# ACT takes the high half of x, the normalising of a group's rows and the rows' numbers; POOL stores two results before and two after the low half of x

### What does this kernel compute?

```python
x = x + gnn(layernorm(x), adj)      # conv1 (1 tap), conv2 (17 taps), exp(-dist) * adj, GRU
y = layernorm(x)                    # (x - mean) / sqrt(var + eps)
e = argmax(y @ router_w.T + router_b)               # one expert of 32 for each row
x = x + relu(relu(y @ W1[e] + b1[e]) @ W2[e] + b2[e])
```

### What does the change do?

- ACT writes `xnT_hi` from the same PSUM bank as `xnT`, right behind it; before, DVE made it from `xnT` after its addition for `xc_t`.
- ACT makes `t_yn` of the groups picked in the steps, at the end of its step; late groups stay on DVE. A row now carries -mean/std (`R_SHIFT`) and not -mean, made by one more POOL multiply a step.
- The row numbers are kept as floats in `row` and raised by ACT each step; DVE's addition and copy of them are gone.
- POOL stores two results ahead of `xnT_lo` and two behind it.
- PE counts the experts of quad q-1 ahead of `gate_n_h`'s product and not behind it.

```diff
@@ -29,7 +29,7 @@
 TOP = (1 << 20) - 1
 
 
-R_X, R_NEGM, R_RSTD, R_ID, ROW = 0, D, D + 1, D + 2, D + 4
+R_X, R_SHIFT, R_RSTD, R_ID, ROW = 0, D, D + 1, D + 2, D + 4
 
 NO_TOKEN = 1 << 20
 
@@ -231,7 +231,7 @@
         slot_e = sb("slot_e", [128, QG, EXPERTS])
         slot_f = sb("slot_f", [128, QG])
         slot = sb("slot", [128, 2, QG], i32)
-        token = sb("token", [128, QG])
+        step_on = sb("step_on", [128, 1])
 
         offered = sb("offered", [128, EXPERTS, TG])
         whole = sb("whole", [128, EXPERTS, TG])
@@ -500,17 +500,21 @@
                     link(pool.tensor_copy(dst, part))
 
                 numbers(rank[:], [[-1, EXPERTS]], EXPERTS, 0)
-                numbers(token[:], [[NODES, QG]], -TOK, 1)
+                link(pool.memset(row[:, :, :, R_ID + 1:ROW], 0.0))
+                for a in range(2):
+                    numbers(row[:, a, :, R_ID], [[NODES, QG]], (a - 2) * TOK, 1)
+                link(pool.memset(step_on[:], 2.0 * TOK))
 
                 numbers(place[:], [[-1, EXPERTS]], TOP - TILE_UNIT, 0)
                 numbers(next_tile[:], [[-1, EXPERTS]], TOP - TILE_UNIT, 0)
                 numbers(four_tiles[:].rearrange("p e j -> p (e j)"), [[0, EXPERTS], [-TILE_UNIT, TG]], 0, 0)
-                link(pool.memset(row[:, :, :, R_ID:ROW], 0.0))
                 link(pool.memset(t_hid[HID:HID + 1, :, :], 1.0))
                 pool.sem_inc(state_zero, 1)
 
             def scatter_rows(q):
 
+                wait_quad(pool, ids_ok, q)
+                wait_quad(pool, ln2_shift, q)
                 pass_quad(pool, slots_ok, q, pool_passed)
                 for g in range(QG):
                     pool.indirect_dma_start(
@@ -519,10 +523,10 @@
                         in_=row[:, q.par, g, :], in_offset=None, bounds_check=RING_ROWS - 1,
                         oob_is_err=False).then_inc(scattered[q.par], 16)
 
-            def scatter_results(n):
+            def scatter_results(n, tiles=range(TG)):
 
                 pass_quad(pool, t_out_ok, n, pool_passed)
-                for t in range(TG):
+                for t in tiles:
                     pool.indirect_dma_start(
                         out=out_rows[:, :],
                         out_offset=bass.IndirectOffsetOnAxis(ap=ids[:, n.par, t:t + 1].bitcast(u32), axis=0),
@@ -548,13 +552,19 @@
                     wait_quad(pool, ln2_nv, back)
                     pool.tensor_tensor(row[:, back.par, :, R_RSTD], veps[:, 2 + back.par, :], minus_half[:], ALU.pow
                                        ).then_inc(ln2_rstd, 1)
+                    wait_quad(pool, ln2_rstd, back)
+                    pool.tensor_tensor(row[:, back.par, :, R_SHIFT], row[:, back.par, :, R_SHIFT],
+                                       row[:, back.par, :, R_RSTD], ALU.mult).then_inc(ln2_shift, 1)
                 n = pick_at(q, 3)
                 if n.exists():
-                    scatter_results(n)
+                    scatter_results(n, range(0, 2))
                 if front.exists():
                     wait_quad(pool, xnT_hi_ok, front)
                     pool.tensor_tensor(xnT_lo[:, p, :], xnT[:, p, :], f(xnT_hi[:, p, :]), ALU.subtract
                                        ).then_inc(xnT_lo_ok, 1)
+                if n.exists():
+                    scatter_results(n, range(2, TG))
+                if front.exists():
                     wait_quad(pool, odd_hi_ok, front)
                     pool.tensor_tensor(h1_lo[:, p, ODD, :, PAD // 2:PAD // 2 + HALF],
                                        odd_nodes(h1[:, p, :, PAD:PAD + NODES]),
@@ -616,6 +626,16 @@
             act.wait_ge(template, 1)
 
             act.dma_start(tiles_v[RING - 1, EXPERTS - 1], fill_row).then_inc(filled, 16)
+
+            def normalize_rows(n):
+
+                rows = rows_of(n, False)
+                wait_rows(act, n, False)
+                wait_quad(act, t_turned, n + (-2))
+                for t in range(TG):
+                    last = act.activation(t_yn[:, n.par, t, :], rows[:, t, R_X:R_X + D], ACT.Identity,
+                                          bias=rows[:, t, R_SHIFT:R_SHIFT + 1], scale=rows[:, t, R_RSTD:R_RSTD + 1])
+                last.then_inc(t_yn_ok, 1)
 
             def turn_rows(n, source):
 
@@ -661,10 +681,18 @@
                     act.activation(x_keep[:, p, :, :], x_nat[:, p, :, :], ACT.Copy).then_inc(x_kept, 1)
                     wait_quad(act, xnT_done, front)
                     wait_quad(act, gru_d, front + (-2))
-                    act.activation(xnT[:, p, :], bank[2], ACT.Copy).then_inc(xnT_full, 1)
+                    act.activation(xnT[:, p, :], bank[2], ACT.Copy)
+                    wait_quad(act, gate_n_i, front + (-2))
+                    act.activation(xnT_hi[:, p, :], bank[2], ACT.Copy).then_inc(xnT_hi_ok, 1)
                     wait_quad(act, adjT_done, front)
                     wait_quad(act, att_ok, front + (-2))
                     act.activation(adjT[:, p, :], bank[3], ACT.Copy).then_inc(adjT_ok, 1)
+                if back.exists():
+                    if back.n == 0 and back.it is None:
+                        act.wait_ge(state_zero, 1)
+                    wait_quad(act, x2_ok, back)
+                    act.activation(row[:, back.par, :, R_ID], row[:, back.par, :, R_ID], ACT.Identity,
+                                   bias=step_on[:]).then_inc(ids_ok, 1)
                 if q.exists():
 
                     wait_quad(act, xc_t, q)
@@ -717,6 +745,9 @@
                     act.activation(work[:, E_, :], bank[2], ACT.Exp, scale=2.0).then_inc(exp_ok, 1)
                     wait_quad(act, msg_sum, front)
                     act.activation(msg[:, p, :], msg[:, p, :], ACT.Relu).then_inc(msg_ok, 1)
+                n = pick_at(q, 1)
+                if n.exists():
+                    normalize_rows(n)
 
             run_steps(act, step)
 
@@ -757,7 +788,7 @@
                 layer_stats(q, 0, x_nat[:, q.par, :, :], negm[:, q.par, :], ln1_stats, ln1_mv, ln1_nv)
 
             link(dve.memset(fill_row, 0.0))
-            link(dve.memset(fill_row[:, R_ID:R_ID + 1].bitcast(i32), NO_TOKEN))
+            link(dve.memset(fill_row[:, R_ID:R_ID + 1], float(NO_TOKEN)))
             dve.sem_inc(template, 1)
             input_stats(Quad(0))
 
@@ -821,13 +852,11 @@
                 ranks = bank[1][:, EXPERTS * QG:2 * EXPERTS * QG].rearrange("p (g e) -> p g e", g=QG)
                 counts = bank[1][:, 2 * EXPERTS * QG:2 * EXPERTS * QG + EXPERTS]
                 then(q, slot_sum, dve.tensor_tensor(slot_e[:], ranks, over_graphs(place[:]), ALU.add))
-                dve.tensor_scalar(token[:], token[:], float(TOK), None, ALU.add)
                 dve.tensor_tensor(place[:], counts, place[:], ALU.add).then_inc(places_ok, 1)
                 then(q, slot_mine, dve.tensor_tensor(slot_e[:], slot_e[:], onehot[:], ALU.mult))
                 then(q, slot_float, dve.tensor_reduce(slot_f[:], slot_e[:], AX.X, ALU.add))
 
                 wait_scatter(dve, q + (-2))
-                dve.tensor_copy(row[:, q.par, :, R_ID].bitcast(i32), token[:])
                 then(q, slot_int, dve.tensor_scalar(slot[:, q.par, :], slot_f[:], -1.0, float(TOP), ALU.mult, ALU.add))
                 dve.tensor_scalar(slot[:, q.par, :], slot[:, q.par, :], RING_ROWS - 1, None, ALU.bitwise_and
                                   ).then_inc(slots_ok, 1)
@@ -874,12 +903,14 @@
             def prepare(n, late):
 
                 p, rows = n.par, rows_of(n, late)
-                wait_rows(dve, n, late)
-                wait_quad(dve, t_turned, n + (-2))
-                for t in range(TG):
-                    last = dve.tensor_scalar(t_yn[:, p, t, :], rows[:, t, R_X:R_X + D], rows[:, t, R_NEGM:R_NEGM + 1],
-                                             rows[:, t, R_RSTD:R_RSTD + 1], ALU.add, ALU.mult)
-                last.then_inc(t_yn_ok, 1)
+                if late:
+                    wait_rows(dve, n, late)
+                    wait_quad(dve, t_turned, n + (-2))
+                    for t in range(TG):
+                        last = dve.tensor_scalar(t_yn[:, p, t, :], rows[:, t, R_X:R_X + D],
+                                                 rows[:, t, R_RSTD:R_RSTD + 1], rows[:, t, R_SHIFT:R_SHIFT + 1],
+                                                 ALU.mult, ALU.add)
+                    last.then_inc(t_yn_ok, 1)
 
                 wait_quad(dve, t_hid_ok, n + (-2))
                 pass_quad(dve, picked, n, dve_passed)
@@ -892,9 +923,11 @@
             def results(n, source, late):
 
                 p, rows = n.par, rows_of(n, late)
+                if not late:
+                    wait_rows(dve, n, late)
                 wait_quad(dve, t_out_done, n)
                 wait_results(dve, n + (-2))
-                dve.tensor_copy(ids[:, p, :], rows[:, :, R_ID].bitcast(i32))
+                dve.tensor_copy(ids[:, p, :], rows[:, :, R_ID])
                 dve.scalar_tensor_tensor(out=t_out[:, p, :, :], in0=by_graph(source), scalar=0.0,
```

(21 more changed lines are left out.)

### What does the profiler show before the change?

How to read it: one execution, slowest core, us unless ns; L and a number is a source line. 1 busy time by engine, 2 the same in 40 slices (tenths; PEclk the granted TensorE clock), 3 DMA queues, 4 the chain that set the end, 5 groups by cost and what they waited for, 6 DMA issues and landing times.

```text
span 1034.6 us, 20047 instructions
## 1 busy us (share of the span) xinstructions
PE 906.3 (88%) x5990; PEld 786.4 (76%) x5990; DVE 754.4 (73%) x2575; ACT 408.2 (39%) x757; POOL 629.6 (61%) x671
## 2 busy tenths in 40 slices
PE   3999999999999999999999999999999999338781
PEld 2888888888888888888888888888888888226560
DVE  6367777777788777778887777777777777548860
ACT  3344444444444444443344444444444443013330
POOL 4445556555555666666766666666666665606775
PEclk9899999999999999999999999999999999556675
DMA  5004111111011111111111111111111111233320
GB/s 137 23 22 73 32 32 32 31 31 32 22 42 43 52 53 53 52 51 51 51 40 37 37 52 46 49 49 51 51 51 51 41 32 32 79 94 85 86 77 0
DMA packets 79517, 50.60 MB, mean 49 GB/s; under 512 B 15573, under 2 KB 75161, under 8 KB 79332
## 3 DMA queue, kind: packets, MB, share of 16 engines
q1 hardware_dynamic: 60434, 30.54, 11.2%
q0 software_dynamic: 9408, 17.16, 5.0%
q10 hardware_dynamic: 9618, 2.22, 1.3%
HBM read 30.60 MB, written 21.37 MB: 50 GB/s over the span
## 4 chain that ended last, share of the span: by engine, by line
POOL 38%; issue 28%; DVE 10%; PE 10%; ACT 6%; SPq 2%; DMA 2%; POOLq 1%; DVEq 1%; ACTq 0%
POOL sorted_rows L516 9%; POOL out L526 7%; POOL xn L460 4%; POOL rstd L457 4%; POOL xnT_lo L556 4%; POOL att L576 3%; POOL h_lo L564 3%; PE psum L1093 3%; PE psum L1095 2%; PE psum L1094 2%; ACT work L699 1%; ACT h_hi L694 1%; DMA rows_in<-sorted_rows 1%; POOL row L549 1%; ACT h_hi L707 1%
## 5 line engine op out<-in xcount | busy, mean ns | idle before, releaser
L1093 PE MATMUL psum<-h_hi,wt_hi 128*128 128x256 f32 x832 | 249.1, 299 | 0.0
L1095 PE MATMUL psum<-h_hi,wt_lo 128*128 128x256 f32 x832 | 238.1, 286 | 0.0
L1094 PE MATMUL psum<-h_lo,wt_hi 128*128 128x256 f32 x832 | 237.6, 286 | 0.0
L526 POOL DMA_INDIRECT out<-t_out,ids x160 | 158.9, 993 | 74.1 <-issue 46.4
L1093 PEld LDWEIGHTS psum<-h_hi,wt_hi 128*128 128x128 f32 x832 | 157.6, 189 | 6.7 <-issue 4.2
L516 POOL DMA_INDIRECT sorted_rows<-row,slot x128 | 129.2, 1010 | 49.0 <-issue 41.5
L1095 PEld LDWEIGHTS psum<-h_hi,wt_lo 128*128 128x128 f32 x832 | 157.2, 189 | 0.0
L1094 PEld LDWEIGHTS psum<-h_lo,wt_hi 128*128 128x128 f32 x832 | 157.1, 189 | 0.0
L559 POOL TENSOR_TENSOR h_lo<-h,h_hi 128x256 fp32r<-128x256 f32 x32 | 23.6, 738 | 145.8 <-ACT h_hi L694 145.8
L1093 PE MATMUL psum<-xnT_hi,wt_hi 128*128 128x512 f32 (+1 forms) x160 | 68.8, 430 | 31.7 <-POOL xnT_lo L556 27.6
L624 ACT ACTIVATE t_ynT<-psum 128x512 f32<-128x512 f32 x40 | 23.9, 598 | 138.9 <-PE psum L1103 136.3
(11 more groups left out here) (180 smaller groups left out, 2294.2 us busy)
## 6 DMA issues: line engine op xcount, KB each, us to landing
rows_in<-sorted_rows SPq DMA_DIRECT2D x160, 66.0 KB, 1.9
x_nat<-in_x SPq DMA_DIRECT2D x32, 256.0 KB, 3.3
adj_nat<-in_adj SPq DMA_DIRECT2D x32, 256.0 KB, 3.0
out<-t_out,ids POOLq DMA_INDIRECT x160
sorted_rows<-row,slot POOLq DMA_INDIRECT x128, 2.3
sorted_rows<-fill_row ACTq DMA_DIRECT2D x17, 66.0 KB, 1.6
work<-in_L_gnn_conv_w SPq DMA_DIRECT2D x1, 1088.0 KB
sorted_rows<-fill_row SPq DMA_DIRECT2D x16, 66.0 KB
```

Of the source, the lines that this page charges most:

```text
L526: pool.indirect_dma_start(out=out_rows[:, :], out_offset=bass.IndirectOffsetOnAxis(ap=ids[:, n.par, t:t + 1].bitcast(u32), axis=0), in_=t_ ...
L1093: pe.matmul(dst, wh, hi, start=start, stop=False)
L1094: pe.matmul(dst, wh, lo, start=False, stop=False)
L1095: return pe.matmul(dst, wl, hi, start=False, stop=stop)
```

### How long did it take before?

| | |
|---|---|
| time, median of 3 runs | 1037.39 us (1036.43 to 1037.44) |
| time of the profiled execution | 1036.35 us |
| its span | 1034.6 us |
| granted TensorE clock, mean | 0.937 |
| PE busy | 906.3 us (88%) |
| DVE busy | 754.4 us (73%) |
| POOL busy | 629.6 us (61%) |
| ACT busy | 408.2 us (39%) |
| DVE `t_yn`, L880, 160 times | 45.3 us, 348 ns each |
| ACT `t_hid`, L633, 32x128, 160 times | 44.3 us, 347 ns each |
| POOL result stores, L526, 160 times | 158.9 us, 993 ns each |

### Faster or slower?

Faster: a run takes 3.2% less time than it did.

| | before | changed |
|---|---|---|
| time, median | 1037.41 us (4 runs, 1036.43 to 1037.48) | 1003.85 us (4 runs, 1002.64 to 1005.86) |
| time and span of the profiled execution | 1036.35 and 1034.6 us | 1004.85 and 1003.0 us |
| granted TensorE clock, mean | 0.937 | 0.94 |

The ratio is 0.9681, with a 95% interval of 0.9661 to 0.9700: the kernel is 33.6 us faster. First the head of the page of the changed kernel.

A forecast was written before the change was run, and what follows sets the result against it. The prediction took PE to set the pace in steps with picks. 27.6 us of PE wait goes, a little may return, other small stops give perhaps 1 us: 1037.4 - 27 = 1010 us, range 1003 to 1024.

The forecast's parts named there:

- The two stores fit into POOL's 4.4 us of idle time ahead of `h_lo`: On POOL, ahead of the first h_lo: the two stores put back need 2.54 us, and POOL idles 4.4 us a step there.
- The new POOL multiply costs at most 1.04 us: On POOL ahead of xnT_lo: the added small multiply takes at most the 1.04 us of the power on the same tile.
- ACT has `xnT_hi` ready far sooner: ACT writes the high half straight after xnT, at about 511.5 us by the timeline and not at 513.9.
- ACT's `t_yn` takes about 1.4 us and fits into its wait: On ACT: four normalisations, about 1.4 us at 347 ns each, fit into its 2.5 us wait before nmp_hi.
- DVE isn't what PE waits for, and the other small PE stops give perhaps 1 us: DVE's shed work only makes the rest come sooner; small PE stops other than that for xnT_lo give perhaps 1 us.
- 27.6 us of PE wait for `xnT_lo` goes: Ahead of conv1: PE's whole-run wait for POOL's low half, 27.6 us, goes; a little may come back as other waits.
- The late groups: The 18 late groups of tiles after the last quad were to stay unchanged.
- The forecast way to a slower kernel: ACT, in order, delays xnT's followers, adjT or nmp_hi over 1 us a step: about 1044 us; chance of slower 0.05.

### Why the time fell by more than forecast

The prediction said 1010 us (1003 to 1024); the time is 1003.85 us. The direction and the main mechanism held, but terms of the sum were mis-sized in both directions, so that the total came out closer than its parts.

**Main cause: `xnT_lo` stood behind four result stores of POOL, on a chain that closes on itself.** POOL's step runs through to `xnT_lo`, PE's conv1 waits for it, and from there ACT, POOL and DVE lead to the start of POOL's next step. Before, this loop set the pick step, and not PE as the forecast had it: about 16.3 us to `xnT_lo` and 11.5 us from it to the next step, together 27.8 us, while PE waited about 1 us. (POOL's second `rstd` that the forecast put at 526.40 us starts at 526.35; the step is 27.8 us either way.) With two stores behind `xnT_lo` it starts 13.6 to 14.2 us into the step (once 14.7), PE no longer waits for it, and the step is 26.19 us with PE busy 99.5%. Splitting the stores alone in the old kernel gave 1018.4 us (19.3 of 33.6 us); undoing the split alone in the changed kernel gave 1043.5 us, more than before the change, with the same 11.5 us behind `xnT_lo` in the steps whose clock didn't fall.

**"The two stores fit into POOL's 4.4 us of idle time ahead of `h_lo`": right.** That idle time is now about 2.5 us and PE waits for no `h_lo`.

**"The new POOL multiply costs at most 1.04 us": right as a bound.** The instruction takes 0.20 us, but from the start of the power ahead of it to the first store it is 2.02 us and was 1.24, so it costs 0.78 us. With the split this is hidden, as 1.2 us are spare. With all four stores ahead of `xnT_lo` again it was not, and the kernel took 1043.5 us; no run leaves out the multiply alone.

**"ACT has `xnT_hi` ready far sooner": right, and worth little.** With the split and the rest of the change kept and `xnT_hi` back on DVE, it ended about 2.1 us later in the pick steps (1.8 to 2.8), and the kernel took 1005.8 us, 1.9 us more: DVE's is just in time in most steps.

**"ACT's `t_yn` takes about 1.4 us and fits into its wait": right in effect, mis-sized.** It takes 1.64 us for four, 480 ns each, where the forecast took 347 ns from an operation on 32 partitions with one operand a partition; here both bias and scale are read from the row. ACT still waits 1.0 us behind it. The Trainium skill ("ScalarE: Activation LUTs", section "What ACT_TABLE_LOAD costs") has 186 ns + 0.833 ns an element, 93 ns more for each such operand, and 93 ns of overlap between neighbours. An estimate worked out from that page's figures is 479 ns for one and 1.64 us for four; the trace agrees.

**"DVE isn't what PE waits for, and the other small PE stops give perhaps 1 us": this is the step that missed.** PE also waited for DVE's `t_yn`. PE around one such wait in the kernel before:

```profile
557.81 0.29 PE L1095 MATMUL psum<-h_hi,wt_lo 128*128 128x256 f32 x1
558.32 0.65 PE L1103 MATMUL psum<-ident,t_yn 128*128 128x128 f32 x4 [0.22 <-DVE t_yn L880]
```

The waits list only 0.2 us for it. But the matmul ahead of the wait is shown busy for 0.29 us, while its neighbours start 0.12 us apart, so the rest of the delay lies under its busy time. PE reached the turn of `t_yn` 2.71 to 2.98 us into its step before (2.88 on the mean of 20 pick steps), 2.94 to 2.98 us with the split alone, and 2.52 us changed. That is 7 us over 20 pick steps against the kernel before, and 9 us against the split alone. With `t_yn` back on DVE and the rest changed PE reached the turn at 2.52 to 2.90 us, 2.64 on the mean, and the kernel took 1006.6 us, so `t_yn`'s own move brings some 3 us. The rest goes to the row numbers, two instructions fewer ahead of DVE's `t_yn`, as far as two kernels show it that both have `xnT_hi` and `t_yn` on DVE: with the row numbers there too PE reached the turn at 2.97 us, with them on ACT at 2.63 us. No run moved them alone.

**"27.6 us of PE wait for `xnT_lo` goes": right for the pick steps, wrong for the others.** About 19 us of it lay in the pick steps and went. Of 3.1 us in the startup 2.8 are still there. The last 5.3 us lay in the ten early steps, in which POOL stores no results; there PE's next wait, for DVE's one-hot and its `xc_t`, takes the place of that for `xnT_lo`, and the steps fall only by 0.3 us each. That needs PE's new order, to which the forecast gave nothing: with it undone the early steps take 246.6 us, as before (246.3), against 243.7. So some 5.5 us that the forecast counted did not come, and the 7 us of `t_yn`, which it didn't count, stood in for them. Had both come, the time would have been about 998 us, below the range: that it lies just inside is in part luck.

**The late groups: 1.5 us shorter, the startup 2.5 us longer.** Neither is shown to come from the change. Over all kernels the startup took between 59.7 and 64.3 us, and the part behind the last turn between 150.8 and 153.2 us. Two kernels with the same row-number setup and PE order as the changed one had startups of 59.9 and 60.0 us, and the split alone in the old kernel had 59.7 us. In these three the granted clock from 21 to 32 us was 1.00. In the changed kernel's profiled execution it was 0.73, and in the kernel before, whose startup took 61.1 us, 0.77. So the new setup itself costs at most some 0.3 us.

**The forecast way to a slower kernel**, ACT in its order holding up PE, didn't happen: ACT is busy 55% of a pick step, and PE stands idle there for 0.07 us ahead of its product of `xnT` and `wmsg` and 0.05 us ahead of the turn of the finished quad. The sum given for that way doesn't come out either: 1.2 us in each of 32 steps beyond the gain is 38 us and would make 1076 us; the 1044 us fit a net loss of 0.2 us a step.

### What carries over to other kernels?

An instruction that waits for nothing can still be the bottleneck where it stands ahead, in its engine's order, of the one that the busy engine needs: move it into that engine's idle time behind it, and check that the idle time is longer than what is moved. Size a wait of PE by the distance between the same two matmuls in two kernels and not by the listed wait alone, which showed 0.22 us of a delay of 0.45 us here. Before adding up a wait over the whole run, look at each kind of step for the wait that comes next: in the early steps it was nearly as long as the one taken away.

### What did the runs show of the hardware?

- With all four stores ahead of `xnT_lo`, PE's granted clock fell to 0.50 (1.2 GHz) behind four of eight waits of 1.7 to 2.2 us, for 3.2 us in the one that was looked at closely, and 512-column matmuls started 0.43 us apart and not 0.23; behind the other four it stayed at 1.00, and so it did behind all waits of up to 1.5 us of the kernel before in these steps. A step with it lost 0.6 to 0.8 us more.
- A POOL multiply on 128x4 elements took 0.20 us, but the indirect store behind it began 0.7 us after its end, where it had begun 0.2 us after the end of the power.
- The power on the same 128x4 elements took 1.04 us on POOL, five times the multiply; POOL's other power of this size (`rstd`) mostly took 1.5 us.
